# Layer norms of a fused transformer kernel: the rows are centred and scaled by the weight row while GpSimd computes the power

## The edit

In `stats`, DVE now goes on after the variance: it subtracts the mean from each half and multiplies by the weight row (`gain`, broadcast to all partitions), into `XH`; where no gain is given (two norms) it only subtracts. `normalise` is one product of `XH` by the power. `turn` adds the bias column alone, or for the two norms without a gain uses both columns as before. `affine` on POOL is one sum, and the second bias that three of them added is summed into the first bias's row once, ahead of time. The banks of the product before a norm come free with `centred0` in place of the normalised halves. The row table is loaded in two parts, the first with stage 0's rows; two weight rows of stage 3 are added to it. Besides, PE, ACT and DVE leave out each wait whose semaphore and value they have already waited for (`new`); the diff has this at every wait, and it is shown once here.

```diff
 def stats(st):                       # DVE
...
     ins.then_inc(sem["variance"], 1)
+    if not st.norm:
+        return
+    own(st, "turned", "turned_by_dve", "affined")
+    if new("variance", st.end["variance"]):
+        dve.wait_ge(sem["variance"], st.end["variance"])
+    if st.gain:
+        rows_here(st.gain)
+    for t in range(TT):
+        if st.gain:
+            at = ROW_AT[st.gain][0]
+            ins = dve.scalar_tensor_tensor(out=XH[s][:, t, :], in0=src[t], scalar=MV[s][:, t, 0:1],
+                                           in1=ROW[:, at:at + D], op0=ALU.subtract, op1=ALU.mult)
+        else:
+            ins = dve.tensor_tensor(XH[s][:, t, :], src[t], MV[s][:, t, 0:1].to_broadcast([128, 128]),
+                                    ALU.subtract)
+    ins.then_inc(sem[f"centred{s}"], 1)

 def normalise(st):                   # DVE
-    own(st, "rstd", "variance", "turned", "turned_by_dve", "affined", "residual")
-    for t in range(TT):
-        dve.tensor_scalar(XH[s][:, t, :], src[t], MV[s][:, t, 0:1], RS[s][:, t:t + 1],
-                          ALU.subtract, ALU.mult).then_inc(sem[f"normed{s}"], 1)
+    own(st, "rstd", f"centred{s}")
+    for t in range(TT):
+        dve.tensor_tensor(XH[s][:, t, :], XH[s][:, t, :], RS[s][:, t:t + 1].to_broadcast([128, 128]),
+                          ALU.mult).then_inc(sem[f"normed{s}"], 1)

 def turn(st):                        # DVE, half 1
     if st.g:
-        ins = dve.tensor_scalar(dst, src, col(st.g[0]), col(st.g[1]), ALU.mult, ALU.add)
+        ins = dve.scalar_tensor_tensor(out=dst, in0=src, scalar=col(st.g[0]),
+                                       in1=col(st.g[1]).to_broadcast([128, 128]), op0=ALU.mult, op1=ALU.add)
+    elif st.b:
+        ins = dve.tensor_scalar(dst, src, col(st.b), None, ALU.add)

 def turn(st):                        # ACT, half 0
+    elif st.b:
+        act.activation(dst[:, half], w[:, half], ACT.Identity, bias=col(st.b)).then_inc(sem["turned"], 1)

 def affine(st):                      # POOL
-    pool.wait_ge(rows_loaded, 32)
-    link(pool.tensor_tensor(X[:, :, :], XH[0][:, :, :], row(st.g), ALU.mult))
-    ins = pool.tensor_tensor(X[:, :, :], X[:, :, :], row(st.b), ALU.add)
-    if st.then:
-        link(ins)
-        ins = pool.tensor_tensor(X[:, :, :], X[:, :, :], row(st.then), ALU.add)
-    ins.then_inc(sem["affined"], 1)
+    rows_here(st.b)
+    pool.tensor_tensor(X[:, :, :], XH[0][:, :, :], row(st.b), ALU.add).then_inc(sem["affined"], 1)
+    if st.name == "f2":
+        sum_of_rows("L1_b3", "D_b0")

 def prebias(st):                     # POOL
+    if st.name == "p0":
+        sum_of_rows("L0_b1", "L0_cbo")
+        sum_of_rows("L0_b2", "L0_fb2")

 def out_product(st):                 # ACT, the copy of the residual out of PSUM
-    act.wait_ge(sem["variance"], st.base["variance"] + 1)
+    if new("centred0", st.base["centred0"] + 1):
+        act.wait_ge(sem["centred0"], st.base["centred0"] + 1)

 # SP, the loads after stage 0's first attention
     load_rows()                      # now ROW[:, 0:FIRST_ROWS] only
-    for i in (4, 2, 5, 6):
+    for i in (4, 2):
+        load_mats(i)
+    load_later_rows()                # the rest of ROW, and FC2B
+    for i in (5, 6):
         load_mats(i)

+def new(what, value):                # one table for each of PE, ACT and DVE
+    if passed.get(what, 0) >= value:
+        return False
+    passed[what] = value
+    return True
...
-    pe.wait_ge(sem["prob"], n)
+    if new("prob", n):
+        pe.wait_ge(sem["prob"], n)
```

More of the change, by code:

```diff
@@ L134, in uses @@
         return {"turned": 1}, [("turned", 1)]
+    if kind == "stats" and p["norm"]:
+        return {"variance": 1, f"centred{p['s']}": 1, "rstd": 1}, []
     if kind == "stats":
@@ L205, in uses @@
         if p["acc"] == "X":
-            return {"residual": 1}, [("residual+normed0", 1)]
-        if p["acc"]:
-            return {}, [("normed0", TT)]
+            return {"residual": 1}, [("residual+centred0", 1)]
         return {}, [(f"centred{p['s']}", 1)]
@@ L334, in attention, with norm @@
                 add("values", f"{n}v{e}", needs, attn=n, g=e, mask=mask)
-    def norm(n, src, needs=None, s=0, of=None):
+    def norm(n, src, needs=None, s=0, of=None, gain=None):
         if of:
[L339 to L343, removed]
+            add("stats", f"{n}s", [of, *(needs or ())], s, src="PSUM", of=of, norm=True, gain=gain)
+        else:
+            add("stats", f"{n}s", needs, s, src=src, norm=True, gain=gain)
+        add("normalise", n, s=s)
     def norm_onto(n, f, of, g, biased, dst, s=0):
-        add("stats", f"{n}s", [of], s, src="PSUM", of=of)
+        add("stats", f"{n}s", [of], s, src="PSUM", of=of, norm=False)
         add("centre", n, [f"{n}s"], s, of=of, g=g)
@@ L405, in program_steps @@
     project("o0", wo="L0_o", bv="L0_bv", acc="R", target=["p0"])
-    norm("n0", "R", of="o0")
-    add("turn", "h1", src="XH", dst="XT", g=("L0_g1", "L0_b1"), after=("norm", "n0"))
-    add("affine", "f0", ["n0"], g="L0_g1", b="L0_b1", then="L0_cbo")
+    norm("n0", "R", of="o0", gain="L0_g1")
+    add("turn", "h1", src="XH", dst="XT", b="L0_b1", after=("norm", "n0"))
+    add("affine", "f0", ["n0"], b="L0_b1", then="L0_cbo")
     attention("a1", "L0_cq", "L0_cbq", 1, False, ["h1"], ["f0"])
     project("o1", wo="L0_co", bv="L0_cbv", acc="R")
-    norm("n1", "R", of="o1")
-    add("turn", "h2", src="XH", dst="XT", g=("L0_g2", "L0_b2"), after=("norm", "n1"))
-    add("affine", "f1", ["n1"], g="L0_g2", b="L0_b2", then="L0_fb2")
+    norm("n1", "R", of="o1", gain="L0_g2")
+    add("turn", "h2", src="XH", dst="XT", b="L0_b2", after=("norm", "n1"))
+    add("affine", "f1", ["n1"], b="L0_b2", then="L0_fb2")
     feed_forward("ff0", "XT", ["h2"], w1="L0_f1", b1="L0_fb1", w2="L0_f2", b2="L0_fb2", chunks=4, mask=None,
                  target=["f1"])
-    norm("n2", "R", ["f1"], of="ff0")
-    add("turn", "x1", src="XH", dst="XT", g=("L0_g3", "L0_b3"), after=("norm", "n2"))
-    add("affine", "f2", ["n2"], g="L0_g3", b="L0_b3", then=None)
+    norm("n2", "R", ["f1"], of="ff0", gain="L0_g3")
+    add("turn", "x1", src="XH", dst="XT", b="L0_b3", after=("norm", "n2"))
+    add("affine", "f2", ["n2"], b="L0_b3", then=None)
     add("rowmask", "m0", ["f2"])
@@ L423, in program_steps @@
     add("addz", "z0", [f"a2r{PAIRS - 1}"])
-    norm("n3", "R")
-    add("turn", "y1", src="XH", dst="XT", g=("L1_g1", "L1_b1"), after=("norm", "n3"))
-    add("affine", "f3", ["n3"], g="L1_g1", b="L1_b1", then=None)
+    norm("n3", "R", gain="L1_g1")
+    add("turn", "y1", src="XH", dst="XT", b="L1_b1", after=("norm", "n3"))
+    add("affine", "f3", ["n3"], b="L1_b1", then=None)
     add("nonzero", "nz", ["y1"])
@@ L430, in program_steps @@
     add("addz", "z1", [f"a3r{PAIRS - 1}"])
-    norm("n4", "R")
-    add("turn", "y2", src="XH", dst="XT", g=("L1_g2", "L1_b2"), after=("norm", "n4"))
-    add("affine", "f4", ["n4"], g="L1_g2", b="L1_b2", then=None)
+    norm("n4", "R", gain="L1_g2")
+    add("turn", "y2", src="XH", dst="XT", b="L1_b2", after=("norm", "n4"))
+    add("affine", "f4", ["n4"], b="L1_b2", then=None)
     add("mask_bias", "p1", ["f4"], b="L1_fb2")
@@ L436, in program_steps @@
                  target=["p1"])
-    norm("n5", "R", ["ff1", "f4"])
-    add("turn", "x2", src="XH", dst="XT", g=("L1_g3", "L1_b3"), after=("norm", "n5"))
-    add("affine", "f5", ["n5"], g="L1_g3", b="L1_b3", then="D_b0")
+    norm("n5", "R", ["ff1", "f4"], gain="L1_g3")
+    add("turn", "x2", src="XH", dst="XT", b="L1_b3", after=("norm", "n5"))
+    add("affine", "f5", ["n5"], b="L1_b3", then="D_b0")
     linear_keys("ls", 1, "XT", ("S_k", "S_v"), ["x2"])
@@ L451, in program_steps @@
     norm_onto("n10", "f10", "ffd", "D_g2", "p10", "X")
-    norm("n11", "X")
-    add("turn", "q3", src="XH", dst="XT", g=("L3_g1", "L3_b1"), after=("norm", "n11"))
+    norm("n11", "X", gain="L3_g1")
+    add("turn", "q3", src="XH", dst="XT", b="L3_b1", after=("norm", "n11"))
     keys_and_values("a5", "KT", ("L3_ck", "L3_cv"), "L3_cbk", None, False, ["k3", f"a1v{GROUPS - 1}"], 1, "a1")
@@ L459, in program_steps @@
     project("o4", wo="L3_o", bv="L3_bv", acc="X", target=["p4"])
-    norm("n13", "X", of="o4")
-    add("turn", "q4", src="XH", dst="XT", g=("L3_g2", "L3_b2"), after=("norm", "n13"))
+    norm("n13", "X", of="o4", gain="L3_g2")
+    add("turn", "q4", src="XH", dst="XT", b="L3_b2", after=("norm", "n13"))
     attention("a5", "L3_cq", "L3_cbq", None, False, ["q4"])
@@ L488, in __init__ @@
         self.acc, self.mask, self.b, self.set = p.get("acc"), p.get("mask"), p.get("b"), p.get("set")
-        self.on = p.get("on")
+        self.on, self.norm, self.gain = p.get("on"), p.get("norm"), p.get("gain")
         self.g, self.k = p.get("g"), p.get("k")
@@ L564, in plan @@
         own[s] |= {what: count[what] for what in n}
-        if kind == "centre" or kind == "normalise" and p.get("of"):
+        if kind == "centre" or kind == "stats" and p["norm"] and p.get("of"):
```

(48 more changed lines are left out.)

381 lines of the change are left out of this document (255 added, 126 removed), and 2 rows, old and new, of the table ROWS.

## The program it belongs to

```python
def _layernorm(x, g, b):
    mu = jnp.mean(x, axis=-1, keepdims=True)
    var = jnp.mean(jnp.square(x - mu), axis=-1, keepdims=True)
    return (x - mu) / jnp.sqrt(var + LN_EPS) * g + b
# stage 0 (stages 1 and 3 use their norms in the same places)
x = _layernorm(x + _mha(x, x, ...), ln1_g, ln1_b)
x = _layernorm(x + _mha(x, enc, ...), ln2_g, ln2_b)
x = _layernorm(x + relu(x @ w1 + b1) @ w2 + b2, ln3_g, ln3_b)
# stage 2 adds its norms onto the residual
x = x + layernorm(msg, g, b)
```

## Baseline

| | |
|---|---|
| time, median of 3 runs | 269.07 us (267.85 to 269.18) |
| the profiled execution: time, span of its slowest core | 269.05 us, 267.3 us |
| busy share of the span: PE, DVE, ACT, POOL | 88%, 60%, 46%, 18% |
| chain that ended last, by engine | PE 19%; DVE 8%; ACT 4%; DMA 2%; POOL 1%; issue 1%; DVEq 0% |
| DVE waits for the power (line 1876 for line 1673) | 7.7 us, 10 times |
| first bias on POOL (line 1699) waits for the row table and the bias behind it | 11.0 us, once |
| granted TensorE clock, mean of each core | 0.987 to 1.000 |

### Profiler output for the unedited kernel

One profiled execution on the slowest core, in us unless ns is written; L12 is line 12 of the kernel. 1 busy time (PEld: TensorE's weight loads), 2 busy tenths in 40 slices (PEclk: granted clock), 3 DMA queues, 4 the chain that ended last, 5 costly groups with the idle time before them and its releaser, 6 DMA issues. The chain is left out here.

```text
span 267.3 us, 5230 instructions; the slowest of 8 cores (264.3 to 267.3 us)
## 1 busy us (share of the span) xinstructions
PE 236.3 (88%) x1817; PEld 152.7 (57%) x1817; DVE 160.6 (60%) x559; ACT 123.5 (46%) x262; POOL 49.0 (18%) x123
## 2 busy tenths in 40 slices
PE   7688988899898999787988898997998899899996
PEld 3355654464564886364544464645744464489995
DVE  6778266975526965788756575457924793342111
ACT  6347813467136564133762202125781367455552
POOL 7811011141231110203203521220201030110000
PEclk9899999999999999997999999999999999999999
DMA  6240586500001320032000000002500100000000
GB/s 141 71 129 3 170 274 235 175 1 23 10 0 31 89 103 1 7 90 94 4 20 12 0 0 0 4 0 50 170 1 2 29 0 4 0 4 0 0 2 20
DMA packets 10225, 13.15 MB, mean 49 GB/s; under 512 B 1120, under 2 KB 7384, under 8 KB 10072
## 3 DMA queue, kind: packets, MB, share of 16 engines
q1 hardware_dynamic: 10056, 12.79, 16.1%
q10 hardware_dynamic: 144, 0.04, 0.1%
HBM read 10.27 MB, written 0.13 MB: 39 GB/s over the span
## 5 line engine op out<-in xcount | busy, mean ns | idle before, releaser
L1531 ACT ACTIVATE P<-ST 128x512 f32<-128x512 f32 (+1 forms) x96 | 51.9, 581 | 14.7 <-PE ST L1162 9.4
L2062 DVE TENSOR_REDUCE NEG<-SA 128x2 f32<-128x512 f32 x48 | 29.8, 681 | 2.1 <-PE SA L1116 1.9
L947 PE MATMUL SA<-max_pick,identb 128*128 128x512 bf16 x124 | 31.0, 379 | 0.0
L1203 PE MATMUL W<-P,V 128*32 128x256 f32 (+1 forms) x384 | 24.4, 376 | 0.3 <-ACT P L1531 0.2
L1673 POOL TENSOR_TENSOR RS<-MV,minus_half 128x2 f32<-128x2 f32 x15 | 10.6, 707 | 76.7 <-DVE MV L1867 76.7
L2058 DVE CUSTOM_DVE_ANT_0 HB<-SA,mask_q 128x256 f32<-128x256 f32 x64 | 22.4, 420 | 1.8 <-PE SA L1116 1.7
L1116 PE MATMUL SA<-PK,PQ 128*128 128x256 bf16 (+1 forms) x96 | 16.7, 279 | 6.7 <-ACT PQ L1509 2.5
L1509 ACT ACTIVATE PQ<-W,ones_row 64x512 bf16<-64x512 f32 x20 | 13.6, 682 | 17.8 <-PE W L1057 17.6
L1708 POOL TENSOR_SCALAR HL<-NEG 128x8 bf16<-128x8 f32 x24 | 5.6, 235 | 85.1 <-DVE NEG L2062 45.2
L1601 ACT ACTIVATE HB<-ST,COL 128x256 f32<-128x256 f32 x32 | 15.0, 474 | 12.7 <-PE ST L1258 11.7
L1396 PEld LDWEIGHTS W<-EXPERT,HB 128*128 128x128 f32 x120 | 18.0, 191 | 1.4
(11 more groups left out here) (294 smaller groups left out, 448.7 us busy)
## 6 DMA issues: line engine op xcount, KB each, us to landing
EXPERT<-in_expert_mats SPq DMA_DIRECT2D x8, 512.0 KB, 4.7
ROW<-in_rows SPq DMA_DIRECT2D x1, 1796.0 KB
SQ<-Q SPq DMA_DIRECT2D x36, 32.0 KB
MAT<-in_mats SPq DMA_DIRECT2D x2, 512.0 KB, 11.9
MAT<-in_mats SPq DMA_DIRECT2D x1, 768.0 KB, 12.5
MAT<-in_mats SPq DMA_DIRECT2D x1, 704.0 KB, 5.4
SK<-K SPq DMA_DIRECT2D x18, 32.0 KB
MAT<-in_mats SPq DMA_DIRECT2D x1, 516.0 KB, 13.5
```

Of the source, the lines that this page charges most:

```text
L947: pe.matmul(SA[0][:, :], identb[:, :], max_pick[:, :, :].rearrange("p j c -> p (j c)"), start=True, stop=True)
L1203: last = pe.matmul(bank[32 * j:32 * j + 32, first:SEQ], v[:, kt, at:at + PV_ROWS], P[:, *probs(g, j, kt * SEQ, SEQ - first)], start=(kt == ...
L1531: act.activation(P[:, *probs(st.g, st.k, 0, used)], ST[n % EXP_BANKS][:, 0:used], ACT.Exp, scale=ATTN_SCALE).then_inc(sem["prob"], 1)
L2062: ins = dve.tensor_reduce(dst, tile, AX.X, ALU.max)
```

## Expected

The prediction took one serial chain of small steps on each core as the bound. Norms 1.4 us, repeated waits 0.5, POOL's bias work 0.2 and row table 0.2 gave 269.07 - 2.3 = 266.8 us, range 265.2 to 268.7.

## On the chip

The kernel now needs 1.2% less time.

The changed kernel takes 266.01 us (median of 4 runs, 264.63 to 266.09) against 269.12 us for the kernel before (median of 4, 267.85 to 269.23): ratio 0.9883, 95% interval 0.9839 to 0.9927.

What follows compares the result with a forecast made beforehand.

Steps and rivals of the forecast that it cites:

- Subtraction and weight in the idle time of DVE: At the layer norms, subtraction moves into DVE's idle 0.72 us during POOL's power, weight free; one SBUF product stays behind.
- The charge of 0.06 us: Per norm, for the product starting late behind the centring: 0.79 us after the power's start against 0.72 us.
- The sum for the norms, 1.4 us: Nine chain norms: 0.16 us for five from PSUM, up to 0.08 us more, and about 0.10 us for four from SBUF.
- the five norms with a source in PSUM: On the chain, 0.13 + 0.09 - 0.06 = 0.16 us each, up to 0.08 us more for the second half.
- the 0.09 us that the sum gave it for the copy: Copy out of PSUM after the turn: only adding a bias takes 0.37 us, scaling too 0.46 us, so 0.09 us less.
- the four norms with a source in SBUF: On the chain, about 0.10 us gained each, with the first half 0.06 us shorter.
- the row that was named: Profile row for the old normalising pass from SBUF, two in 0.60 us; basis for a first half 0.06 us shorter.
- The way to the other side: In-order DVE: centring late or amid attention's maxima ends after the power, costing 0.35 us per norm: 270.2 us; slower 0.06.
- The repeated waits, estimated at 0.5 us: Repeated waits dropped on PE, ACT and DVE: 0.5 us gained; the chain shows 0.05 us in DVE's sequencer at one.
- POOL's bias work 0.2 us: One bias pass on POOL for two or three, mostly off the chain: 0.2 us gained.
- the row table 0.2 us: Row table in two loads, so that the first biases come earlier: 0.2 us gained.

## Looking back

### Why the prediction was right

**The main cause.** The kernel is 3.1 us faster (266.01 for 269.12 us) for two reasons of nearly the same size: each layer norm of the main chain leaves less behind POOL's power, and PE, ACT and DVE no longer look at semaphores whose value they have already seen. What follows counts in stretches: from one norm's power to a later norm's, the shortest of the eight cores of the profiled execution. By stretches the change saved 2.93 us in all. With the old form of the norm put back alone, the stretches behind the first norm's power lengthen by 1.59 us. With only the repeated waits put back they lengthen by 1.26 us.

The norm's part has three sources. The pass behind the power is shorter: 0.49 us for two halves, which was 0.73 us from PSUM. The turned copy no longer scales: 0.37 for 0.46 us on ACT, and with the weight applied late again 0.04 to 0.07 us came back at each of the four norms that are read from PSUM and have a weight row. And the PSUM bank comes free earlier: with only that release put back, 0.13 and 0.26 us came back at the two norms whose turn takes the same bank.

**Subtraction and weight in the idle time of DVE: right.** The prediction let the centring run while POOL works and charged 0.06 us for a late end. At the norm of stage 3 that follows its self attention the centring ends 0.66 us behind the power's start, the power 0.72 us, and the product begins at 0.77 us against 0.76 us for the old instruction. But it holds only together with the dropped waits: with those put back the product began at 0.87 us. The charge of 0.06 us was 0.05 us too high at this norm.

**The sum for the norms, 1.4 us: near the measured 1.59 us, but made up otherwise, and so near partly by luck.** For the five norms with a source in PSUM 0.16 to 0.24 us each was forecast, 1.2 us at most. They brought 1.58 us. Three of them brought 0.17 to 0.24 us. Two brought 0.40 and 0.55 us, since PE had also waited for the bank of the source. The prediction had priced only instructions, and the release of the bank, which the change moves from the product to the centring, was not in its sum. One of the five, the last norm, has no weight row: its copy still takes 0.46 us, so the 0.09 us that the sum gave it for the copy were not to be had, and it brought 0.17 us.

For the four norms with a source in SBUF about 0.10 us each was forecast, 0.4 us, and together they brought 0.02 us. The 0.06 us of this that came from the shorter pass don't follow from the row that was named, two halves in 0.60 us, but from the 0.34 us of one such half in the trace. Two of these norms brought 0.13 and 0.14 us. One lost 0.27 us (below). One, the first norm of stage 1, brought 0.02 us: there POOL goes from the power straight to a bias pass, and DVE's product takes 0.91 us for both halves and not 0.49 us (before, 0.99 us for 0.60 us), as this timeline of the kernel after shows:

```profile
106.06 0.72 POOL L1784 TENSOR_TENSOR RS<-MV,minus_half 128x2 f32<-128x2 f32 x1 [9.23 <-DVE MV L2027]
...
106.75 0.72 POOL L1820 TENSOR_TENSOR CC<-CC,ROW 128x256 f32<-128x256 f32 x1
106.91 0.91 DVE L2051 TENSOR_TENSOR R<-R,RS 128x128 f32<-128x128 f32 x2
```

The Trainium skill, "SBUF — State Buffer", section "Who interferes with whom", says that a VectorE instruction with two SBUF inputs contends with a GpSimd instruction that reads SBUF. The row agrees: the product runs 0.42 us longer beside POOL's pass.

**The way to the other side came true, at one norm of ten.** The prediction named it: DVE is in order, so a centring amid other work could push the product behind the power. It feared attention's maxima. It happened at the last norm of stage 1, where a copy of attention keys (0.68 us) stood between the statistics and the normalising pass. Before the change it filled POOL's time. Now the centring does, the product waits for both, and with the old form back that stretch was 0.27 us shorter. Moving the copy behind the turn brought the product forward but lengthened the stretch by 0.13 us, as PE then waited for the copy. The forecast for this case, a loss of 0.35 us at each norm and 270.2 us, was rough: nine norms give 3.15 us and 269.9 us.

**The repeated waits, estimated at 0.5 us: the term that was most wrong.** With every repeated wait put back the stretches lengthen by 1.26 us, without the start. The estimate went by one 0.05 us entry of DVE's sequencer in the chain. From the start of ACT's copy of the queries to DVE's next instruction it was 0.68 us before and is 0.51 us after, 0.17 us at one place, and the two stretches that hold little more than a feed-forward part grew by 0.10 and 0.11 us with the waits put back. This is most of why the kernel came out 0.8 us below the forecast. Since the two parts help each other, 1.59 and 1.26 us overlap by some tenths, and how much each would bring alone on the old kernel was not measured.

**POOL's bias work 0.2 us and the row table 0.2 us: right in size for the first, not isolated for the second.** With POOL's passes repeated one stretch grew by 0.23 us. The row table was not put back in any run, and only the two traces speak: PE's addition of X in the first output product waited for POOL before and doesn't now, and from PE's turn of the attention's output to the statistics it is 1.31 us (37.45 to 38.76) for 1.64 us (37.61 to 39.25), 0.33 us.

### What to carry to other kernels

Where a long serial chain passes through a slow engine, put into its wait everything that doesn't need its result, and count what comes free with it: an operand moved from PSUM to SBUF releases its bank too, and that was worth 0.13 and 0.26 us at the two norms where the next step wanted the bank, of 0.40 and 0.55 us that the new form brought there. Before filling an idle gap, look at what the order already puts there, since an in-order engine pushes it behind the wait. Several semaphores looked at in front of one short instruction on the chain are a cost to be read from the distance between two instructions, not from the sequencer's share.

### What the runs showed of the hardware

The granted clock halves on some cores and not on others that do nearly the same. In the kernel after, core 5 and core 2 each have about 2 us in which TensorE is busy for 0.9 us; then core 5 is granted 0.77 and 0.50 (the lower of the two levels, 1.2 GHz), and core 2 stays at 1.00. Windows of core 5 and then of core 2 (window, PE busy, PEld, DVE, ACT, POOL, granted clock, DMA share, GB/s):

```profile
118.00:120.00 2.00, 0.88 (x7) 0.28 (x5) 2.00 (x6) 1.18 (x2) 0.00 (x0) 1.00 0.98 374
120.00:122.00 2.00, 1.57 (x11) 0.88 (x10) 2.00 (x5) 0.38 (x1) 1.12 (x3) 0.77 0.13 49
122.00:124.00 2.00, 2.00 (x9) 1.11 (x8) 1.35 (x3) 0.74 (x2) 0.43 (x2) 0.50 0.00 0
```

```profile
116.00:118.00 2.00, 0.92 (x9) 0.64 (x6) 2.00 (x5) 1.36 (x2) 0.00 (x0) 1.00 0.81 292
118.00:120.00 2.00, 1.53 (x12) 0.65 (x10) 2.00 (x5) 0.26 (x1) 1.08 (x3) 1.00 0.10 36
```

It costs 1.1 us from the first norm of stage 1 to the side stream's norm after it (22.6 for 21.5 us), on one to four cores of every profiled execution but one, in the kernel before as in the kernel after. A second such place lies in the first stretch. Core 0 of the kernel after, which needs 39.6 us up to the first norm's power:

```profile
10.00:12.00 2.00, 0.75 (x4) 0.58 (x5) 0.13 (x1) 0.04 (x1) 1.66 (x5) 0.70 0.21 49
12.00:14.00 2.00, 2.00 (x12) 1.34 (x10) 1.76 (x9) 0.00 (x0) 1.83 (x7) 0.50 0.22 49
```

Core 4, whose TensorE is busy for 1.05 us from 10 to 12 us, keeps 1.00 throughout and needs 37.8 us. Core 5 has both losses, a mean clock of 0.987, and is the slowest core (264.4 us). In the kernel with the banks freed late no core of any run reads 0.987, which helps to see how a kernel slower in its stretches by 0.39 us had the lower device time, 265.33 us. So device times that lie within 1 us of each other say little here about a part worth a few tenths.

An instruction with two pointer operands took longer than one with a single pointer when its source was in PSUM, 128x128 in fp32: the old pass, with mean and power both as pointers, 0.41 us, and the centring, with one pointer and a row, 0.35 us; DVE's turned copy with weight and bias as pointers 0.41 us, with the bias alone 0.35 us. With the source in SBUF the old pass took 0.34 us with its two pointers. Whether the pointer or another trait of the instruction makes the difference was not tested.
